# Combining the first mixture's rows inside the second projection, block by block, with GpSimd and ScalarE sharing the work

### What is the reference?

```
h = h + ffn0(layernorm(h))          # each token: two of 8 experts, y0 * w0 + y1 * w1
x = layernorm(h)                    # mean and variance over the 256 columns
Q = x @ Wq.T + bq                   # second attention
K = x @ Wk.T + bk
V = x @ Wv.T + bv
```

### Which lines change?

The first layer's combining is no phase of its own any more; it is done inside `project` of the second layer, for one block of four tiles at a time. The `combine` phase stays for the last layer only.

- ScalarE issues the loads of the expert rows: three blocks at the start, then block p + 3 after the first split of block p.
- GpSimd weights the first choice of a block and adds the residual (`first_choice`), three blocks ahead; for block 0 VectorE does it.
- VectorE adds the weighted second choice, takes statistics, and computes mean and variance (`combine_block`), two blocks ahead; ScalarE takes the root per block, and VectorE the inverse just before it normalizes (`norm_block`).
- In the second layer the third part of the split (`third_part`) is computed by GpSimd instead of VectorE.

```diff
+            rows = sb("y_rows", [P, 4, K, LT, D])
+            first = sb("first_choice", [P, 4, LT, D])
...
             def _(act):
+                def load_rows(p):
+                    for k in range(K):
+                        act.dma_start(rows[:, p % 4, k], y_src[k, p * LT:(p + 1) * LT].rearrange("n p d -> p n d")
+                                      ).then_inc(rows_in[p], 16)
...
+                if not rope:
+                    for p in range(3):
+                        load_rows(p)
+                    for p in range(2):
+                        act_moments(act, n, var_ready, root_ready, slice(p * LT, (p + 1) * LT), p + 1)
                 move_x(0)
...
                     act.activation(part[0][:], rot[:] if rope else raw[:, p % 2], ACT.Copy).then_inc(split1, 1)
+                    if not rope and p + 2 < NP:
+                        act_moments(act, n, var_ready, root_ready, slice((p + 2) * LT, (p + 3) * LT), p + 3)
+                    if not rope and p + 3 < NP:
+                        act.wait_ge(added, LT * p)
+                        load_rows(p + 3)
...
             def _(dve):
+                def combine_block(p):
+
+                    tiles = slice(p * LT, (p + 1) * LT)
+                    if p == 0:
+                        dve.wait_ge(rows_in[0], 16 * K)
+                    for c in range(LT if p == 0 else 0):
+                        dve.scalar_tensor_tensor(out=first[:, 0, c, :], in0=rows[:, 0, 0, c, :],
+                                                 scalar=t.weight[:, 0, c:c + 1], in1=t.h[:, c, :],
+                                                 op0=ALU.mult, op1=ALU.add).then_inc(own_added, 1)
+                    for c in range(LT):
+                        j = p * LT + c
+                        if p == 0:
+                            dve.wait_ge(own_added, c + 1)
+                        elif c == 0:
+                            dve.wait_ge(first_added, p)
+                        dve.scalar_tensor_tensor(out=t.h[:, j, :], in0=rows[:, p % 4, 1, c, :],
+                                                 scalar=t.weight[:, 1, j:j + 1], in1=first[:, p % 4, c, :],
+                                                 op0=ALU.mult, op1=ALU.add).then_inc(added, 1)
+                    for c in range(LT):
+                        j = p * LT + c
+                        dve.wait_ge(added, j + 1)
+                        dve.bn_stats(n.stats[:, j, :], t.h[:, j, :]).then_inc(stats_ready, 1)
+                    for c in range(LT):
+                        dve.wait_ge(stats_ready, 2 * LT * p + c + 1)
+                        dve.bn_aggr(t.mv[:, p * LT + c, :], n.stats[:, p * LT + c, :]).then_inc(stats_ready, 1)
+                    dve.wait_ge(stats_ready, 2 * LT * (p + 1))
+                    dve_variance(dve, chain, t, n, var_ready, tiles)
+
+                def norm_block(p):
+                    dve_inverse(dve, chain, t, n, var_ready, root_ready, slice(p * LT, (p + 1) * LT), p + 1)
+                    norm(p)
...
+                    combine_block(0)
+                    norm_block(0)
+                    combine_block(1)
...
                 for p in range(NP):
-                    if p + 1 < NP:
+                    if p + 1 < NP and rope:
                         norm(p + 1)
+                    if p + 1 < NP and not rope:
+                        norm_block(p + 1)
+                    if p + 2 < NP and not rope:
+                        combine_block(p + 2)
...
-                    if p:
+                    if p and rope:
                         third_part(p - 1)
...
             def _(pool):
+                def first_choice(p):
+                    pool.wait_ge(rows_in[p], 16 * K)
+                    if p >= 4:
+                        pool.wait_ge(added, LT * (p - 3))
+                    for c in range(LT):
+                        j = p * LT + c
+                        pool.tensor_scalar(first[:, p % 4, c, :], rows[:, p % 4, 0, c, :], t.weight[:, 0, j:j + 1], None,
+                                           ALU.mult).then_inc(weighted, 1)
+                    pool.wait_ge(weighted, LT * p)
+                    pool.tensor_tensor(first[:, p % 4], first[:, p % 4], t.h[:, p * LT:(p + 1) * LT, :], ALU.add
+                                       ).then_inc(first_added, 1)
+
+                def third_part(p):
+                    pool.wait_ge(split2, p + 1)
+                    if p:
+                        pool.wait_ge(part_out[2], 16 * 4 * p)
+                    pool.tensor_tensor(part[2][:], rest[:], part[1][:], ALU.subtract).then_inc(split3, 1)
+
+                if not rope:
+                    first_choice(1)
+                    first_choice(2)
+                    for p in range(NP):
+                        if p + 3 < NP:
+                            first_choice(p + 3)
+                        third_part(p)
```

More of the change, by code:

```diff
@@ L385, in dve_aggregate, with dve_variance, dve_inverse @@
     dve.wait_ge(stats_ready, 2 * TILES)
-def dve_moments(dve, chain, t, n, var_ready, root_ready, tiles=slice(0, TILES), count=1):
+def dve_variance(dve, chain, t, n, var_ready, tiles):
     chain(dve.tensor_copy(t.mean[:, tiles], t.mv[:, tiles, 0]))
     dve.tensor_scalar(n.var[:, tiles], t.mv[:, tiles, 1], EPS, None, ALU.add).then_inc(var_ready, 1)
+def dve_inverse(dve, chain, t, n, var_ready, root_ready, tiles, count):
     dve.wait_ge(var_ready, count)
@@ L400, in dve_moments @@
     chain(dve.reciprocal(inv, inv))
+def dve_moments(dve, chain, t, n, var_ready, root_ready, tiles=slice(0, TILES), count=1):
+    dve_variance(dve, chain, t, n, var_ready, tiles)
+    dve_inverse(dve, chain, t, n, var_ready, root_ready, tiles, count)
 def project(nc, t, a, layer):
@@ L409, in project @@
     rope = layer == 0
+    K = MOE0.top
     with ExitStack() as own:
         sb, ps = buffers(nc, own, f"proj{layer}")
+        if not rope:
+            rows = sb("y_rows", [P, 4, K, LT, D])
+            first = sb("first_choice", [P, 4, LT, D])
+            n = moment_buffers(sb)
+            y_src = t.y_rows[0][0:K * B * S, :].rearrange("(k n p) d -> k n p d", k=K, p=P)
         xn = sb("xn", [P, 2, LT, D])
@@ L428, in project @@
                    "rest_ready", "split3", "v_out", "tables_in", "v_set", "scaled",
-                   "part0_out", "part1_out", "part2_out") as (
+                   "part0_out", "part1_out", "part2_out", "first_added", "added", "stats_ready", "var_ready", "root_ready",
+                   "chain", "weighted", "own_added", *[f"rows{p}_in" for p in range(0 if rope else NP)]) as (
                 block, normed, turned, x_ready, qk_ready, v_ready, raw_ready,
                 v_staged, m_ready, pool_m_ready, even_ready, odd_ready, split1, split2,
-                rest_ready, split3, v_out, tables_in, v_set, scaled, *part_out):
+                rest_ready, split3, v_out, tables_in, v_set, scaled, part0_out, part1_out, part2_out,
+                first_added, added, stats_ready, var_ready, root_ready, chain_sem, weighted, own_added, *rows_in):
+            part_out = (part0_out, part1_out, part2_out)
             @block.tensor
@@ L528, in third_part @@
                     dve.tensor_tensor(part[2][:], rest[:], part[1][:], ALU.subtract).then_inc(split3, 1)
-                norm(0)
+                chain = Chain(dve, chain_sem)
+                def combine_block(p):
[23 more added lines that the diff above has]
+                    dve.wait_ge(stats_ready, 2 * LT * (p + 1))
+                    dve_variance(dve, chain, t, n, var_ready, tiles)
+                def norm_block(p):
+                    dve_inverse(dve, chain, t, n, var_ready, root_ready, slice(p * LT, (p + 1) * LT), p + 1)
+                    norm(p)
+                if rope:
+                    norm(0)
+                else:
+                    combine_block(0)
+                    norm_block(0)
+                    combine_block(1)
                 if rope:
@@ L568, in _ @@
                                       ).then_inc(rest_ready, 1)
-                third_part(NP - 1)
+                if rope:
+                    third_part(NP - 1)
             @block.gpsimd
@@ L1743, in _, with combine @@
                     pool.wait_ge(y_out[s], 16 * len(range(s, NT, NX)))
-def combine(nc, t, a, layer, m, out):
-    K, CT = m.top, 4
+def combine(nc, t, m, out):
+    CT = 4
     NL = TILES // CT
     with ExitStack() as own:
[L1752 to L1760, removed]
+        sb, _ = buffers(nc, own, "combine")
+        rows = sb("y_rows", [P, NL, CT, D])
+        src = t.y_rows[1][0:B * S, :].rearrange("(n p) d -> n p d", p=P)
+        with phase(nc, *[f"rows{i}_in" for i in range(NL)], "added", "stored") as (block, *sems):
+            rows_in, added, stored = sems[0:NL], sems[NL], sems[NL + 1]
@@ L1762, in _ @@
             @block.vector
             def _(dve):
-                chain = Chain(dve, chain_sem)
                 for l in range(NL):
[L1766 to L1792, removed]
+                    dve.wait_ge(rows_in[l], 16)
```

(12 more changed lines are left out.)

### Where does the old version spend its time?

The page is one execution under the profiler, slowest core; times in us unless marked ns, Lnnn a source line. Parts: engine busy times, 40 slices in busy tenths (PEclk is TensorE's granted clock), DMA queues, the critical chain, the costliest instruction groups (busy, mean ns, idle before and its releaser), DMA issues. The chain is left out here.

```text
span 2990.8 us, 48554 instructions
## 1 busy us (share of the span) xinstructions
PE 2433.6 (81%) x16539; PEld 1533.1 (51%) x16539; DVE 1617.2 (54%) x3762; ACT 1285.2 (43%) x2743; POOL 639.6 (21%) x1060
## 2 busy tenths in 40 slices
PE   4673888888876099999983959999999999993475
PEld 2341333333326099999981524555555555552453
DVE  4586776777735211111116658776776766732833
ACT  0241555555652033333321625565665655661032
POOL 7352333333332511111110000000000000001443
PEclk6785999999995599999996969999999999996587
DMA  4245443443302323322313772232214222105365
GB/s 115 80 145 134 71 66 55 73 67 68 61 13 50 131 83 102 125 94 93 125 48 134 231 129 34 39 55 49 40 39 68 38 41 48 35 14 127 79 179 192
DMA packets 216508, 252.12 MB, mean 84 GB/s; under 512 B 38844, under 2 KB 166796, under 8 KB 216133
## 3 DMA queue, kind: packets, MB, share of 16 engines
q1 hardware_dynamic: 172614, 168.61, 25.8%
q0 software_dynamic: 19776, 44.22, 4.7%
q10 hardware_dynamic: 23872, 36.19, 3.8%
HBM read 276.06 MB, written 87.74 MB: 122 GB/s over the span
## 5 line engine op out<-in xcount | busy, mean ns | idle before, releaser
L1034 ACT ACTIVATE attn_prob<-attn_ps_scores_and_out 128x512 f32<-128x512 f32 (+3 forms) x1792 | 886.4, 555 | 678.2 <-PE attn_ps_scores_and_out L949 371.8
L734 DVE CUSTOM_DVE_ANT_0 attn_junk<-attn_ps_aux,all_bias_strip 128x1024 bf16<-128x1024 f32 x512 | 612.3, 1223 | 209.5 <-PE attn_ps_aux L717 206.6
L717 PE MATMUL attn_ps_aux<-attn_k_rows,attn_q_rows 96*128 96x512 bf16 (+3 forms) x1792 | 508.5, 372 | 106.6 <-DMA attn_k_rows<-qk_parts 69.9
L949 PE MATMUL attn_ps_scores_and_out<-attn_q_rows,attn_k_rows 122*128 122x512 bf16 (+4 forms) x1792 | 573.0, 363 | 17.9 <-ACT attn_prob L1034 12.8
L734 DVE CUSTOM_DVE_ANT_0 attn_junk<-attn_ps_aux,attn_mask 128x896 bf16<-128x896 f32 (+7 forms) x512 | 362.8, 753 | 110.2 <-PE attn_ps_aux L717 108.3
L956 PE MATMUL attn_ps_scores_and_out<-all_band,all_ident_r 128*128 128x192 f32 (+2 forms) x1280 | 338.4, 360 | 0.0
L717 PEld LDWEIGHTS attn_ps_aux<-attn_k_rows,attn_q_rows 96*128 96x128 bf16 x1792 | 131.3, 99 | 392.4 <-DVE attn_mx L734 203.1
L1569 ACT ACTIVATE experts_hidden<-experts_ps_hidden,kept_b 128x128 f32<-128x128 f32 x568 | 162.1, 367 | 346.8 <-PE experts_ps_hidden L1522 346.8
L956 PEld LDWEIGHTS attn_ps_scores_and_out<-all_band,all_ident_r 128*128 128x128 f32 x1280 | 243.4, 193 | 68.2 <-issue 0.3
L949 PEld LDWEIGHTS attn_ps_scores_and_out<-attn_q_rows,attn_k_rows 122*128 122x128 bf16 (+1 forms) x1792 | 166.3, 98 | 214.6 <-ACT attn_prob L1034 89.4
L985 PE MATMUL attn_ps_scores_and_out<-attn_prob,attn_v 128*32 128x256 f32 x4096 | 274.1, 385 | 0.7 <-ACT attn_prob L1034 0.7
(11 more groups left out here) (234 smaller groups left out, 2427.0 us busy)
## 6 DMA issues: line engine op xcount, KB each, us to landing
experts_w<-L_ffn_W ACTq DMA_DIRECT2D x142, 1024.0 KB
qk_parts<-proj_part SPq DMA_DIRECT2D x192, 128.0 KB, 2.3
attn_q_rows<-qk_parts SPq DMA_DIRECT2D x192, 128.0 KB, 4.1
attn_k_rows<-qk_parts SPq DMA_DIRECT2D x192, 128.0 KB, 6.7
v_rows<-proj_v_stage SPq DMA_DIRECT2D x16, 1024.0 KB, 4.8
attn_v<-v_rows SPq DMA_DIRECT2D x32, 512.0 KB, 7.8
combine_y_rows<-y_rows SPq DMA_DIRECT2D x24, 512.0 KB, 8.1
experts_x_tile<-x_rows SPq DMA_DIRECT2D x71, 128.5 KB, 2.1
```

Source lines behind the costliest of these rows:

```text
L717: mm = pe.matmul(cols[:, h, k0:k1], qst[g % G][0:PROD, j + h, qt * P:(qt + 1) * P], kst[g % G][0:PROD, j + h, k0:k1], start=True, stop=True)
L734: ins = dve.tensor_tensor_reduce(junk[:, n % 4, h * w:(h + 1) * w], cols[:, h, 0:w], added, 1.0, NEG, ALU.add, ALU.max, mx[:, g % 2, c + h ...
L949: mm = pe.matmul(bank, kst[g % G][0:KS, j, kt * P:(kt + 1) * P], qst[g % G][0:KS, j, q0:q1], start=True, stop=True)
L1034: act.activation(prob[:, n % PROB_SLOTS, at:512], psS[:, n % S_SLOTS, at:512], ACT.Exp).then_inc(probs_ready, 1)
```

### How long did it take before?

| | before |
|---|---|
| median of 3 runs | 2996.88 us |
| profiled execution | 2992.51 us |
| its span | 2990.8 us |
| busy: TensorE matmul | 2433.6 us (81%) |
| busy: VectorE | 1617.2 us (54%) |
| busy: ScalarE | 1285.2 us (43%) |
| busy: GpSimd | 639.6 us (21%) |
| second projection, from its first transposition to the last part computed | 1618.4 to 1722.5 us |

### What was expected?

The prediction took VectorE to bound the first combining and the split's remainder-to-third-part loop to bound the projection's blocks, at 14.4 us each; -31 + 22 + 2.5 + 2 = -4.5 us gave 2992 us, range 2978 to 3008.

### Faster or slower?

Change in run time: +0.47%.

The changed kernel takes 3009.57 us (median of 6; 3003.18 to 3016.51) against 2994.74 us before (median of 6; 2986.61 to 2999.71). The ratio is 1.0047, 95% interval 1.0028 to 1.0065: slower by about 14 us. The profiled execution took 3003.18 us, its span 3001.4 us.

A forecast was written before the change was run, and what follows sets the result against it.

The forecast's parts named there:

- The gain at the start: Before the second layer's projection: first transposition needs one block combined, four tiles instead of 32, so it starts 31 us earlier.
- The steady blocks: Projection blocks after the start: seven periods of 14.4 us instead of 11.26 us, costing 22 us.
- the loop around the split: Three-way split in the projection: remainder 2.28, bf16 copy 1.90, third part on GpSimd 4.8, other steps 4.8, together 13.8 us.
- The hindrance between the engines: GpSimd and VectorE in the projection: a 1.21 us vector product took 3.38 us beside GpSimd; period taken as 14.4 us.
- The rival that the prediction named as its way to be slower: Projection: contention lengthens every GpSimd and vector operation, period 17 us, cost 40 us, time near 3010 us; chance of slower 0.24.
- The two small terms: Additions to the projection's cost: 2.5 us for the final third part alone at the end, 2 us for TensorE's clock.
- The last third part: End of the projection: the final block's third part on GpSimd runs alone and costs 2.5 us.
- The clock: TensorE in the projection: more waiting lets its clock fall here and there, costing 2 us.

### Why was the prediction wrong?

The prediction was a gain of 4.5 us, to 2992 us; the kernel became slower by 0.47%, some 14 us, to 3009.57 us.

**The main cause.** The loads of the expert rows are issued by ScalarE behind the root of the preceding block. That root waits for VectorE to combine the preceding block, which waits for GpSimd's first choices, which wait for the loads issued one block earlier. Although the change loads three blocks ahead, each load is thus released by the block before, and a ring forms: 5.97 us to landing, 6.1 us on GpSimd, 5.4 us of second choices, 2.1 us to the root, 19.6 us per block where the projection before had 11.26 us. The seven periods from the first remainder to the last (the remainder is the vector subtraction inside the three-way split, once per block) rose from 78.8 to 120.6 us; four of them took 19.6 to 20.0 us, and 34 of the 42 us were lost in them. With the loads put ahead of the root on ScalarE, and nothing else changed, the seven took 100.8 us, and the kernel was 0.22% faster than the one before instead of 0.47% slower.

The ring is that long because the third part of the split, on GpSimd, holds VectorE's second choices up in it, by 3.8 us in each of five blocks. With the third part given back to VectorE, and the loads left behind the root, the ring stayed closed, but the seven periods took 100.1 us. With both edits they took 96.2 us. So, of the 42 us, 17 us are left without either cause, the third part alone adds 5 us to that, the closed ring alone 4 us, and the two together 24 us. Each cure alone gives back some 20 us, since most of the loss needs both causes at once.

**The gain at the start was right.** It was put at 31 us. From the first product to the first transposition it is 42.5 - 9.4 = 33.1 us; from the first row load to the first remainder it is 66.5 - 37.4 = 29.1 us. What is lost between the two is a wait of 4.6 us: the first transposed block is ready at 1585.7 us, but ScalarE moves it only at 1590.27 us, after the second block's root. No run turned this order alone.

**The steady blocks failed, at the step that put the limit in the loop around the split.** The prediction let each remainder wait for the third part before it, with "2.28 + 1.90 + 4.8 + 4.8 = 13.8 us", then took 14.4 us per block and 22 us in all; the seven periods cost 41.8 us. Two things were wrong in it. First, the loop was mis-sized: the third part takes 4.07 us on GpSimd, not 4.8 (twice a product of 1024 elements, 2.39 us, which the prediction calls a sum), and the other steps 2.75 us (from 1648.89 to 1653.93, less 2.29, in the trace of the run named next), not 4.8. The prediction's 4.8 us were what the old period of 11.26 us left over, and so held waiting too, as TensorE set that period. In the kernel before, with the third part alone moved to GpSimd, the loop took 11.2 us, the seven periods 2.4 us more, and the kernel 1.0013 of before (0.9999 to 1.0027). In the changed kernel this loop sets only the last two periods, where no rows are loaded any more: 12.8 and 11.6 us, 3.2 us over before. Second, the ring through the loads was not looked for at all. It was in the diff: one engine's program puts a wait for a result of the stage (the variance) ahead of the load that feeds the same stage.

**The hindrance between the engines is real, but it is a part.** The prediction allowed 0.6 us per block for it and the first choices together. In the ring it costs 3.8 us: the third part starts on GpSimd 0.08 us ahead of VectorE's second choices, which then take 5.45 us instead of 1.67 us. With the third part given back to VectorE the ring stayed closed, at 15.4 to 16.2 us per block, and the kernel was 0.15% faster than before. The rival that the prediction named as its way to be slower, 17 us per block and 3010 us, met the average period (17.2 us) and the time, and that was luck: the average mixes 19.6 to 20.0 us with 11.6 us. In its mechanism every operation of the two engines is stretched; in the ring GpSimd's operations kept their lengths (0.92, 2.36 and 4.06 us), and only the second choices grew.

**GpSimd's first choices had hardly a price.** They take 6.0 us per block: four products of 0.92 us and a sum of 2.36 us. VectorE did the same work in 1.67 us for the first block. In the ring the whole of it counts.

**The two small terms.** The last third part was to cost 2.5 us at the end; the end, from the last remainder to the attention's first matmul, grew by 0.5 us. The clock was to cost 2 us, and no run isolates it. In the steady periods TensorE's granted clock was 0.86 on average against 1.00 before, and stood at 0.50 (1.2 GHz, the lower of its two levels) in the first 2 us after a wait of 5.6 us for normalized rows. The value matmuls, 3.62 us before, took 4.25 to 4.99 us in three of these blocks, but TensorE was not in the ring, so this set nothing there. In the sixth period, outside the ring, the transposition took 1.94 us instead of 1.05 us, which can have cost 1 us.

**What is left when the ring is cut.** With both edits the seven periods took 96.2 us, still 17 us over before, and the kernel was 0.43% faster (ratio 0.9957). VectorE is then busy for 39.82 us of a stretch of 43.61 us (three blocks), held up by GpSimd for part of it: its normalizing took 696 ns per tile and not 429 ns. The projection before had TensorE busy all the time and VectorE at 21.34 of 33.59 us, 7.1 us per block. Combining in a phase of its own took VectorE some 4.5 us per block (from the first block's first product at 1575.93 us to the second block's at 1580.42 us), so the two add up to 11.6 us, already over the old period of 11.26 us (an estimate from these rows; it is no run's measurement that this sum makes the 17 us). Whether the first choices on VectorE, or issued by SyncE, would gain more was not tried.

### What carries over to other kernels?

When work is said to run several blocks ahead, follow the order on the engine that issues its loads: a wait placed ahead of the issue ties the load to whatever that wait needs, and the depth of the buffers no longer counts. Put the issue ahead of any wait that depends on the stage it feeds. And price a ring by every member, slow engines and transfer latency with them; a sum of engine loads below the period says nothing about it. When a ring has two causes, test each alone and both together: here each alone gave back 20 us, and both only 24 us.

### What did the runs show of the hardware?

In this trace a VectorE operation with two SBUF inputs that starts while GpSimd runs a subtraction is held until that ends. It is not slowed in proportion: of the second choices of the kernel after, one of a group of four takes up to 4.3 us, and the median is 0.48 us. The group of 1653.63 us took 5.45 us, and five groups did so; each ran beside a third part. The time held counts as busy, so VectorE's busy sum rose, from 1617.2 to 1620.8 us, although it had given work away. The tile views of the second choices and of GpSimd's products:

```profile
L579 DVE SCALAR_TENSOR_TENSOR all_h<-proj_y_rows,weight,proj_first_choice x32: 472/480/4297, 1575.8 to 1698.5; 128x256 f32<-128x256 f32 x32
L659 POOL TENSOR_SCALAR proj_first_choice<-proj_y_rows,weight x28: 912/922/2188, 1577.3 to 1690.1; 128x256 f32<-128x256 f32 x28
```

The 4.297 us are one third part (4.06 us) and little more. By the Trainium skill, SBUF — State Buffer, section "Who interferes with whom", the two engines share a port pair under an exclusive lock, and a VectorE instruction with two SBUF inputs contends for it with a GpSimd instruction that reads SBUF. The trace agrees: the four second choices took 1.67 us alone and 5.45 us behind a 4.06 us subtraction.

GpSimd's product with a scalar per partition took 0.92 us for 256 elements, 3.6 ns each, while its two-input sum took 2.35 us for 1024, 2.3 ns each: the one-input operation was the dearer one per element. How much of this is a cost per instruction, and not per element, no row separates. The Trainium skill, GPSIMD Engine Reference, section "Engine selection", calls one-input operations on GpSimd roughly line-rate. For these short tiles the trace does not agree: VectorE's normalizing of a tile of the same size, also one-input, took 0.43 us.
